# Turning x2 by a DRAM trip and a VectorE transpose, the FFN three tiles behind, and layer norm variances on ScalarE

**Profiler page.** The page is one execution under the profiler, slowest core; times in us unless marked ns, Lnnn a source line. Parts: engine busy times, 40 slices in busy tenths (PEclk is TensorE's granted clock), DMA queues, the critical chain, the costliest instruction groups (busy, mean ns, idle before and its releaser), DMA issues.

```text
span 2224.8 us, 34423 instructions
## 1 busy us (share of the span) xinstructions
PE 2169.7 (98%) x10176; PEld 1795.2 (81%) x10176; DVE 1819.1 (82%) x3388; ACT 829.1 (37%) x1623; POOL 1342.2 (60%) x1490
## 2 busy tenths in 40 slices
PE   6999999999999999999999999999999999999998
PEld 5877888888888888888888888888888888878886
DVE  6658888888888888887888888788888888888886
ACT  3353333434333343433334343333434343333422
POOL 4326656575765657575565757556575766657564
PEclk9999999999999999999999999999999999999999
DMA  6434434243433434343342434334243433424342
GB/s 208 158 103 133 121 109 137 95 141 99 127 113 114 131 94 141 99 128 113 115 130 94 141 99 128 112 115 130 94 141 99 129 111 119 131 94 140 96 133 86
DMA packets 284652, 267.19 MB, mean 120 GB/s; under 512 B 61008, under 2 KB 192336, under 8 KB 284624
## 3 DMA queue, kind: packets, MB, share of 16 engines
q1 hardware_dynamic: 284624, 266.84, 38.3%
HBM read 157.68 MB, written 109.05 MB: 120 GB/s over the span
## 4 chain that ended last, share of the span: by engine, by line
PE 81%; DVE 10%; issue 4%; POOL 2%; ACT 1%; DMA 0%; ACTq 0%; SPq 0%; DVEq 0%; POOLq 0%
PE bank L154 34%; PE bank L830 17%; PE bank L159 17%; PE bank L837 9%; PE bank L702 3%; PE bank L614 2%; DVE bd L557 2%; DVE area L645 1%; DVE area L901 1%; DVE row_max L906 1%; DVE bn L691 1%; POOL area L994 1%; DVE p_turned L921 1%; DVE row_sum L912 1%; DVE pT_lo L926 1%
## 5 line engine op out<-in xcount | busy, mean ns | idle before, releaser
L994 POOL TENSOR_TENSOR area<-area,row_max 128x256 f32<-128x256 f32 x512 | 303.9, 615 | 240.9 <-DVE row_max L906 236.2
L154 PE MATMUL bank<-M_hi,xT_hi 128*128 128x512 f32 x1024 | 410.9, 401 | 0.0
L830 PE MATMUL bank<-N_hi,pT_hi 128*128 128x512 f32 x1024 | 402.2, 393 | 0.2
L154 PE MATMUL bank<-M_lo,xT_hi 128*128 128x512 f32 x1024 | 400.7, 391 | 0.0
L830 PE MATMUL bank<-N_lo,pT_hi 128*128 128x512 f32 x1024 | 400.2, 391 | 0.0
L1001 POOL TENSOR_TENSOR area<-area,row_inv 128x512 f32<-128x512 f32 x256 | 326.7, 1276 | 97.2 <-DVE row_inv L915 97.2
L901 DVE SCALAR_TENSOR_TENSOR area<-bank,rs,area 128x512 f32<-128x512 f32 x256 | 192.1, 751 | 176.3 <-PE bank L159 174.2
L850 ACT ACTIVATE area<-area 128x512 f32<-128x512 f32 x256 | 162.1, 633 | 427.1 <-POOL area L994 427.0
L1006 POOL TENSOR_TENSOR rs<-var,minus_half 128x1 f32<-128x1 f32 x128 | 70.5, 551 | 347.8 <-DVE var L698 347.8
L159 PE MATMUL bank<-M_hi,xT_lo 128*128 128x512 f32 x1024 | 274.5, 390 | 3.9 <-POOL xT_lo L724 3.9
L837 PE MATMUL bank<-N_hi,pT_lo 128*128 128x512 f32 x1024 | 276.0, 391 | 1.2 <-DVE pT_lo L926 1.2
(11 more groups left out here) (127 smaller groups left out, 4123.8 us busy)
## 6 DMA issues: line engine op xcount, KB each, us to landing
p_scratch<-area SPq DMA_DIRECT2D x256, 256.0 KB, 2.0
p_moved<-p_scratch SPq DMA_DIRECT2D x1024, 64.0 KB, 2.1
area<-x_dram SPq DMA_DIRECT2D x128, 256.0 KB, 2.7
area<-x_turned_dram SPq DMA_DIRECT2D x128, 256.0 KB, 2.8
y_dram<-area SPq DMA_DIRECT2D x128, 256.0 KB, 2.1
kv_scratch<-area SPq DMA_DIRECT2D x32, 256.0 KB, 2.4
area<-kv_scratch SPq DMA_DIRECT2D x32, 256.0 KB, 3.6
area<-wkv_dram SPq DMA_DIRECT2D x5, 512.0 KB, 4.5
```

What stands on the lines that cost most here:

```text
L154: mm = eng.matmul(ps, sh, mv, start=(n == 0), stop=False)
L830: pe.matmul(O_ps[:], pT_hi[:, k * P:(k + 1) * P], n_cols(mv, k), start=(k == 0 and mv is N_hi), stop=False)
L994: last = pool.tensor_tensor(s, s, row.to_broadcast([P, 2, 4, J2]), ALU.subtract)
```

**Timings so far.**

- median of 3 runs: 2228.66 us (2227.68 to 2231.72)
- the profiled execution's own time: 2226.84 us
- its span in the profile: 2224.8 us
- PE busy (matmuls): 2169.7 us, 98%
- DVE (VectorE) busy: 1819.1 us, 82%
- POOL (GpSimd) busy: 1342.2 us, 60%
- ACT (ScalarE) busy: 829.1 us, 37%
- chain that ended last: PE 81%, DVE 10%, issue 4%, POOL 2%, ACT 1%
- granted TensorE clock, mean: 0.995 of full speed

**Reference program.**

```python
x = x + xattn(ctx, layernorm(x), fside, fside, ...)     # no weights in this layernorm
x = x + tanh(layernorm(x) @ W @ aux1 @ aux2 + bias)

def xattn(x, latents, shift, scale, ln1_w, ln1_b, ln2_w, ln2_b, Wq, Wkv, Wout):
    xn = layernorm(x) * ln1_w + ln1_b                   # the context
    ln = layernorm(latents) * ln2_w + ln2_b             # the rows of x
    q = ln @ Wq
    k, v = split(xn @ Wkv)                              # 16 heads of 64
    q = q * (1 + scale) + shift                         # per batch and head
    return softmax(q @ k.T / 8) @ v @ Wout
```

**Change tried.** x2 no longer goes through TensorE. SyncE writes it to a DRAM scratch and reads it back with four strided reads, and VectorE transposes it in blocks of 32 x 32 into `turned`, one 512-column buffer that it shares with both halves of the probabilities. The FFN of a tile moves one slot later, so x buffers grow from four to eight, and the rows of the FFN weight are put in the matching order on the host. The high and low parts of x2 are made from SBUF. Both layer norms' statistics move from VectorE (three instructions) to ScalarE (four: a sum, its mean negated, a sum of squared differences, the scaled variance; the two wide ones write their unused output to PSUM). The order of instructions within a slot changes on VectorE, ScalarE and GpSimd. Setup tiles move into the shared area, and the prologue and the epilogue are adjusted. The core of the diff:

```diff
-RING = 4
+RING = 8
...
+    x2_scratch = nc.dram_tensor("x2_scratch", (2, P, D), F32, kind="Internal").ap()
...
-        def layernorm_stats(dve, src, bn, mv, var, s_bn_, s_ag_, s_var_, s_rs_, u, mul, add, between=None):
-            dve.bn_stats(bn[:], src).then_inc(s_bn_, 1)
-            dve.wait_ge(s_bn_, u + 1)
-            if between:
-                between()
-            dve.bn_aggr(mv[:], bn[:]).then_inc(s_ag_, 1)
-            dve.wait_ge(s_ag_, u + 1)
-            at_least(dve, s_rs_, u)
-            dve.tensor_scalar(var[:], mv[:, 1:2], mul, add, ALU.mult, ALU.add).then_inc(s_var_, 1)
-
-        def turn(pe, ps, src, s):
-            for k in range(4):
-                tr = pe.transpose(ps[:, k * P:(k + 1) * P], src[:, k * P:(k + 1) * P], ident[:])
-            tr.then_inc(s, 1)
-
-        def ln1_stats(dve, u, r, between=None):
-            x_loaded(dve, u, r)
-
-            layernorm_stats(dve, xr[r], bn1, mv1, var1, s_bn1, s_ag1, s_var1, s_rs1, u, 1.0 + EPS,
-                            EPS * EPS, between)
+        def layernorm_stats(act, src, st, var, eps, s_sum, s_mean, s_sq, s_var, s_rs, u, mul):
+            act.activation(junk_ps[:], src, ACT.Identity, accum_out=st[:, 0:1]).then_inc(s_sum, 1)
+            act.wait_ge(s_sum, u + 1)
+            act.activation(st[:, 1:2], st[:, 0:1], ACT.Identity, scale=-1.0 / D).then_inc(s_mean, 1)
+            act.wait_ge(s_mean, u + 1)
+            act.activation(junk_ps[:], src, ACT.Square, bias=st[:, 1:2], accum_out=st[:, 2:3]).then_inc(s_sq, 1)
+            act.wait_ge(s_sq, u + 1)
+            at_least(act, s_rs, u)
+            act.activation(var[:], st[:, 2:3], ACT.Identity, bias=eps[:], scale=mul / D).then_inc(s_var, 1)
+
+        def ln1_stats(act, u, r):
+            x_loaded(act, u, r)
+
+            layernorm_stats(act, xr[r], st1, var1, eps1, s_xsum1, s_mean1, s_sq1, s_var1, s_rs1, u, 1.0 + EPS)
...
             fetch = not isinstance(t, int) or t + 2 < T
+            if has["x2"]:
+                sp.wait_ge(s_x2, t - 1)
+                sp.dma_start(x2_scratch[m % 2], xr[(m - 2) % RING]).then_inc(s_x2w, 16)
...
+            if has["x2"]:
+                sp.wait_ge(s_x2w, 16 * (t - 1))
+                for a in range(4):
+                    src = x2_scratch[m % 2].rearrange("(g r) (a c) -> a r g c", g=4, a=4)[a]
+                    dst = x2_moved[a * J2:(a + 1) * J2, :].rearrange("p (g c) -> p g c", g=4)
+                    sp.dma_start(dst, src).then_inc(s_x2r, 16)
...
-            def turn_x2():
-                pe.wait_ge(s_x2, t - 1)
-                at_least(pe, s_x2Tl, t - 2)
-                turn(pe, x2T_ps, xr[(m - 2) % RING], s_x2T)
-
...
-                    if q == 1 and has["chain"]:
-                        turn_x2()
...
             def chain():
-                pe.wait_ge(s_x2Th, t - 1)
-                at_least(pe, s_fb, t - 2)
+                pe.wait_ge(s_x2Th, t - 2)
+                at_least(pe, s_fb, t - 3)
                 st = lambda y, k: y[:, k * P:(k + 1) * P]
                 mo = lambda y, k: y[:, k * D:(k + 1) * D]
 
                 def before_lo():
                     if has["fold_m"]:
                         fold_m_pe(pe, t + 1, (0, 1), lambda c: pe.wait_ge(s_sb[c], t + 1))
-                    pe.wait_ge(s_x2Tl, t - 1)
+                    pe.wait_ge(s_x2Tl, t - 2)
                 passes(pe, F_ps[:], [(st(x2T_hi, k), st(x2T_lo, k), mo(W3_hi, k), mo(W3_lo, k)) for k in range(DC)],
                        before_lo).then_inc(s_f, 1)
...
-                act.copy(half_of(pT_hi, q), half_of(p_turned, q)).then_inc(s_pTh[q], 1)
-
-            if has["chain"]:
-                act.wait_ge(s_x2T, t - 1)
-                at_least(act, s_f, t - 2)
-                act.copy(x2T_hi[:], x2T_ps[:]).then_inc(s_x2Th, 1)
+                act.copy(half_of(pT_hi, q), turned[:]).then_inc(s_pTh[q], 1)
+
+            if has["ffn"]:
+                act.wait_ge(s_x2t, t - 2)
+                at_least(act, s_f, t - 3)
+                act.copy(x2T_hi[:], turned[:]).then_inc(s_x2Th, 1)
+            if has["x2"]:
+                act.wait_ge(s_x2, t - 1)
+                layernorm_stats(act, xr[(m - 2) % RING], st2, var2, eps2, s_xsum2, s_mean2, s_sq2, s_var2, s_rs2, t - 2, 1.0)
             if has["scores"]:
                 exp(0)
             if has["attn"]:
                 pT_hi_part(0)
             if has["following"]:
                 xT_split_hi(act, t + 1, (m + 1) % 2)
+                ln1_stats(act, t + 1, (m + 1) % RING)
...
             def turn_p(q):
                 dve.wait_ge(s_pr[q], 64 * t)
+                if q == 0 and has["ffn"]:
+                    dve.wait_ge(s_x2Tl, t - 2)
+                elif q == 0:
+                    at_least(dve, s_pTl[1], t - 1)
+                else:
+                    dve.wait_ge(s_pTl[0], t)
                 blocks = half_of(p_moved, q).rearrange("p (g k j) -> p k g j", g=4, j=J2)
-                dve.transpose(half_of(p_turned, q).rearrange("p (k g r) -> p k g r", k=4, g=4), blocks).then_inc(s_pt[q], 1)
+                dve.transpose(turned[:].rearrange("p (k g r) -> p k g r", k=4, g=4), blocks).then_inc(s_pt[q], 1)
 
             def pT_lo_part(q):
                 at_least(dve, s_o, t - 1)
                 dve.wait_ge(s_pTh[q], t)
-                dve.tensor_tensor(half_of(pT_lo, q), half_of(p_turned, q), half_of(pT_hi, q).bitcast(F32),
+                dve.tensor_tensor(half_of(pT_lo, q), turned[:], half_of(pT_hi, q).bitcast(F32),
                                   ALU.subtract).then_inc(s_pTl[q], 1)
 
-            if has["chain"]:
+            if has["ffn"]:
+                dve.wait_ge(s_x2r, 64 * (t - 2))
+                at_least(dve, s_pTl[1], min(t - 1, T) if isinstance(t, int) else t - 1)
+                blocks = x2_moved[:].rearrange("p (g k j) -> p k g j", g=4, j=J2)
+                dve.transpose(turned[:].rearrange("p (k g r) -> p k g r", k=4, g=4), blocks).then_inc(s_x2t, 1)
+            if has["x2"]:
                 dve.wait_ge(s_o, t - 1)
                 dve.tensor_tensor(xr[r2], O_ps[:], xr[r2], ALU.add).then_inc(s_x2, 1)
-                dve.wait_ge(s_x2, t - 1)
-                layernorm_stats(dve, xr[r2], bn2, mv2, var2, s_bn2, s_ag2, s_var2, s_rs2, t - 2, 1.0, EPS,
-                                (lambda: read_scores(0)) if has["scores"] else None)
-            elif has["scores"]:
+            if has["scores"]:
                 read_scores(0)
+            if has["ffn"]:
+                dve.wait_ge(s_x2Th, t - 2)
+                at_least(dve, s_f, t - 3)
+                dve.tensor_tensor(x2T_lo[:], turned[:], x2T_hi[:].bitcast(F32), ALU.subtract).then_inc(s_x2Tl, 1)
             if has["scores"]:
                 maximum(0)
             if has["attn"]:
                 turn_p(0)
-            if has["chain"]:
-                dve.wait_ge(s_x2Th, t - 1)
-                at_least(dve, s_f, t - 2)
-                dve.tensor_tensor(x2T_lo[:], x2T_ps[:], x2T_hi[:].bitcast(F32), ALU.subtract).then_inc(s_x2Tl, 1)
             if has["scores"]:
                 read_scores(1)
             if first:
                 maximum(1)
             if first:
                 fold_lo(dve, t, range(2, 8), *N_fold)
+            if has["attn"]:
+                pT_lo_part(0)
             if has["scores"]:
                 inverse_sums(0)
-            if has["attn"]:
-                pT_lo_part(0)
             if has["fold_m"]:
                 m_dve(dve, t + 1, range(2))
             if has["attn"]:
                 turn_p(1)
+            if ended(t, m):
+                dve.wait_ge(s_f, t - 2)
+                at_least(dve, s_y, t - 3)
+                dve.wait_ge(s_rs2, t - 2)
+                dve.scalar_tensor_tensor(out=hid, in0=F_ps[:], scalar=rs2[:, 0:1], in1=ffn_bias_row[:],
+                                         op0=ALU.mult, op1=ALU.add).then_inc(s_fb, 1)
             if has["scores"]:
                 inverse_sums(1)
             if has["fold_m"]:
                 m_dve(dve, t + 1, range(2, 4))
-            if has["following"]:
-                ln1_stats(dve, t + 1, (m + 1) % RING, (lambda: pT_lo_part(1)) if has["attn"] else None)
-            elif has["attn"]:
+            if has["attn"]:
                 pT_lo_part(1)
             if has["fold_m"]:
                 m_dve(dve, t + 1, range(4, 6))
             if has["fold_n"] and not first:
                 diag_lo(dve, s_vh, s_vp, t // 8)
...
-            if has["chain"]:
-                pool.wait_ge(s_var2, t - 1)
-                at_least(pool, s_fb, t - 2)
-                pool.tensor_tensor(rs2[:], var2[:], minus_half[:], ALU.pow).then_inc(s_rs2, 1)
             if has["scores"]:
                 subtract_maximum(0)
                 subtract_maximum(1)
             if has["following"]:
                 xT_split_lo(pool, t + 1, (m + 1) % 2)
                 pow1(pool, t + 1)
+            if has["x2"]:
+                pool.wait_ge(s_var2, t - 1)
+                at_least(pool, s_fb, t - 2)
```

(77 more changed lines are left out.)

26 lines of the change are left out of this document (8 added, 18 removed).

**Outcome.** Run time stayed within half a per cent, down by 0.22%.

The changed kernel takes 2224.34 us (median of 10 runs, 2221.75 to 2225.77) against 2229.18 us for the kernel before (10 runs). The ratio is 0.9978, 95% interval 0.9968 to 0.9987: faster, by about 5 us, a change clear of the noise but only about 0.2%, where 29 us had been forecast and 56 us of TensorE's time had been taken away.

A forecast was written before the change was run, and what follows sets the result against it. The prediction took TensorE, busy for 98% of the span, to bound the kernel. Removing transposes saves 56 us, ordinary slots give back 19 and fold slots 8: -29 us, so 2,200 us, range 2,165 to 2,262.

The forecast's parts named there:

- The x2 transposes cost 0.44 us of each tile: On TensorE: removing the four x2 transposes saves 0.35 + 0.09 = 0.44 us per tile, 56 us over 128 tiles.
- The cast slips and TensorE waits 0.2 us in an ordinary slot: Output product's second half: ScalarE's high-part cast slips 0.3 to 0.5 us, so TensorE waits about 0.2 us per ordinary slot.
- The size of the four instructions: ScalarE's layer norm 1 statistics, ahead of the second exponential: about 1.5 us, with waits between them 1.6 to 1.9 us.
- All six slots without a fold wait 0.2 us like the ordinary one, 96 x 0.2 = 19 us: Ordinary slots: TensorE waits about 0.2 us in each of 96, giving 19 us back.
- Slots that fold give back some 8 us: Slots with folds: they give back some 8 us, since ScalarE feeds the folds too.
- VectorE's relief is off the path: On VectorE: three instructions less for each norm against one transpose more, off the path, with no time counted.
- The sum: Whole kernel: -56 + 19 + 8 = -29 us, giving 2,200 us; chance of faster 0.61.

**Why the prediction was right in its main mechanism and wrong in its size.**

**The main cause.** The change takes 0.44 us of TensorE from each of 128 tiles, 56 us, and the kernel became only 5 us faster, 2224.3 us, because inside the batches 42 of the 56 us came back as waits, and another 12 us came on at the two ends. The waits inside the batches come from the layer norms' statistics on ScalarE. With the statistics of both norms left out the changed kernel took 2178.3 us, so 46 us are the price of these instructions where they stand (44 inside the batches, 2 at the start). For 31 of the 46 us it is shown that the place in ScalarE's queue costs and not the load: with layer norm 1's statistics moved, in six of eight slots, from ahead of the second exponential to behind the cast of the probabilities' second half, the kernel took 2193.5 us with the same work and ScalarE just as busy (60% of the span, 59% in the changed kernel). The other 15 us are not taken apart. The kernel with this move is 18 us longer in slots 7, 0 and 1 than the one without statistics, and no better place for them there was tried. Layer norm 2's statistics were never moved by themselves; in slots 2, 3 and 6 they cost nothing, since these are 13.60 us long with them, once layer norm 1's are moved, as without them.

**"The x2 transposes cost 0.44 us of each tile": right.** Ordinary slots ran at 14.07 us before and at 13.60 us in the kernels without the wait.

**"The cast slips and TensorE waits 0.2 us in an ordinary slot": right, in slots 2, 3 and 6, and in part by luck.** 13.80 us against 13.62 us is 0.18 us. The size of the four instructions was set too low, at 1.5 us of work and 1.6 to 1.9 us with the waits between them; it was 2.16 us of work, and the exponential behind them started 2.04 us after their first. How a slip of 0.3 to 0.5 us follows from 1.6 to 1.9 us was not worked out. ScalarE's idle time before the change was not one piece: 1.31 us of it lay ahead of the second exponential and 0.59 us ahead of the cast. In the kernel before:

```profile
1018.33 0.63 ACT L850 ACTIVATE area<-area 128x512 f32<-128x512 f32 x1 [1.31 <-POOL area L994]
```

The four instructions, in the kernel after:

```profile
L697 ACT ACTIVATE bank<-area,st 128x512 f32<-128x512 f32 x256 | 177.3, 693 | 8.4
...
L693 ACT ACTIVATE bank<-area 128x512 f32<-128x512 f32 x256 | 153.0, 598 | 113.9 <-DVE area L942 110.4 <-DMA area<-x_dram 3.4
...
L700 ACT ACTIVATE var<-st,eps 128x1 f32<-128x1 f32 x256 | 75.6, 295 | 8.3
...
L695 ACT ACTIVATE st<-st 128x1 f32<-128x1 f32 x256 | 52.0, 203 | 8.0
...
```

These are ScalarE's groups (busy us, mean ns). The one-column instructions took 203 and 295 ns where 150 had been worked out, and each wide one has an accumulator read of 0.19 us behind it that was not in the sum.

**"All six slots without a fold wait 0.2 us like the ordinary one, 96 x 0.2 = 19 us": the step that failed first.** Slots 4 and 5 had to fall from 28.14 to 27.26 us and rose to 28.81 us. Over the 16 batches the two took 23.7 us more than they should, against 6 us (32 x 0.2) in the sum. In slot 4 the next batch's keys are made ready, and VectorE makes the low part of their diagonal blocks (two instructions, the diagonal step). This is VectorE, GpSimd and ScalarE in the kernel after, from the end of slot 4 on:

```profile
1122.28 2.48 DVE L559 TENSOR_TENSOR bd<-area,bd 64x512 fp32r<-64x512 f32 x2 [0.67 <-ACT bd L569]
...
1122.47 1.72 POOL L720 TENSOR_TENSOR xT_lo<-area,xT_hi 128x512 fp32r<-128x512 f32 x1
...
1124.79 0.71 DVE L939 STREAM_TRANSPOSE turned<-x_moved 128x512 f32<-128x512 f32 x1
1125.42 0.65 DVE L942 TENSOR_TENSOR area<-bank,area 128x512 f32<-128x512 f32 x1
...
1126.90 1.29 POOL L554 TENSOR_TENSOR ku_lo<-area,ku_hi 128x512 fp32r<-128x512 f32 x1
1127.07 1.67 DVE L948 TENSOR_TENSOR x2T_lo<-turned,x2T_hi 128x512 fp32r<-128x512 f32 x1
...
1134.23 0.62 ACT L846 ACTIVATE area<-area 128x512 f32<-128x512 f32 x1
1134.76 0.60 ACT L851 CAST pT_hi<-turned 128x512 fp32r<-128x512 f32 x1
...
1135.41 0.50 PE L826 MATMUL bank<-N_hi,pT_hi 128*128 128x512 f32 x1 [0.51 <-ACT pT_hi L851]
...
```

The diagonal step, the transpose of x2 that is new there and the low part of x2 make VectorE late; ScalarE's statistics then come on top of that, and the second half waits 0.51 us, the first 0.27 us. With the diagonal step moved from slot 4 to slot 5 only 0.3 us per batch came back (28.47 us for the two slots, 2220.0 us in all), while 1.2 us did with layer norm 1's statistics behind the cast (27.57 us). So here too the place of the statistics is the largest part shown. The two causes do not simply add: with all statistics left out the two slots still took 27.96 us, 0.7 us above 27.26. In that kernel VectorE's low part of x2 stood behind a GpSimd instruction in slot 5 and took 1.81 us there, and 1.06 us in the kernel with 27.57 us, where in most slots it takes 0.68 us. That this wait for GpSimd is what is left fits these numbers but was not tested.

**"Slots that fold give back some 8 us": about right if slot 1 is taken with them, and a guess.** The 8 us had no sum behind them. Slots 7, 0 and 1 kept 10.5 of 20.7 us, which is 10.2 us given back; slots 7 and 0 alone gave back 16.9, and slot 1, counted in the forecast as ordinary, became 0.9 us shorter instead of 0.44. They are where the obvious repair fails. With the statistics behind the cast in every slot the kernel took 2219.6 us: in slot 7 TensorE stood idle for 1.81 us behind ScalarE's copies, so that the slot went from 25.16 to 26.2 us, and in 10 of 15 batches it then ran for some 3 us at half of its clock and the slot took 27.2 us. Nearly all the gain of the other slots was gone.

**The ends were not priced: the second step that failed.** The run behind the last x2 became 8.2 us longer and the start 3.5 us, 11.7 us in all, more than twice the measured gain, and the sum held nothing for them. The last x2 and the first FFN product of its tile, first in the kernel before:

```profile
2214.37 0.69 DVE L931 TENSOR_TENSOR area<-bank,area 128x512 f32<-128x512 f32 x1 [3.46 <-PE bank L837]
...
2216.45 0.50 PE L154 MATMUL bank<-W_hi,x2T_hi 128*128 128x512 f32 x1 [0.68 <-ACT x2T_hi L860]
```

and in the kernel after:

```profile
2204.17 0.69 DVE L942 TENSOR_TENSOR area<-bank,area 128x512 f32<-128x512 f32 x1
...
2210.30 0.71 DVE L939 STREAM_TRANSPOSE turned<-x_moved 128x512 f32<-128x512 f32 x1 [1.68 <-DMA x_moved<-x_scratch]
...
2211.72 0.79 PE L153 MATMUL bank<-W_hi,x2T_hi 128*128 128x512 f32 x1 [3.89 <-ACT x2T_hi L856]
2212.31 0.63 PE L153 MATMUL bank<-W_lo,x2T_hi 128*128 128x512 f32 x1
2212.74 0.63 PE L153 MATMUL bank<-W_hi,x2T_hi 128*128 128x512 f32 x1
...
```

and the window of it (window, length, busy of PE, PEld, DVE, ACT, POOL, then the granted clock, the DMA share and GB/s) this:

```profile
2212.00:2216.00 4.00, 4.00 (x10) 3.13 (x11) 0.39 (x1) 0.00 (x0) 0.00 (x0) 0.50 0.05 19
```

From x2 to its first product it was 2.08 us and is 7.55 us. TensorE waited 3.89 us for x2 to come back, and its products then started 0.43 us apart instead of 0.23, at half of full speed: from the first of the twelve to the last 4.9 us instead of 2.6. The two together are nearly the 8.2 us. This is read from the timelines, as no run took the trip alone away; but the statistics have no part in it, since without them the end is as long (18.6 us). The start belongs to the statistics and not to the trip: with the variances on VectorE and the trip kept the first x2 came 0.1 us later than before, not 3.5.

**"VectorE's relief is off the path": true of the changed kernel, and too weak.** Ordinary slots reach 13.60 us with VectorE's work unchanged. But with the variances back on VectorE and the trip kept the kernel took 2298.4 us, 3.2% more than before the change, and TensorE waited for VectorE's low part of the probabilities: with its instructions in that order VectorE does not carry the transpose and the statistics. Another order was not tried.

**The sum.** -56 + 42 inside the batches (8.3 in slots 2, 3 and 6, 23.7 in slots 4 and 5, 10.2 in slots 7, 0 and 1) + 12 at the ends makes -2 us for the two spans; the medians differ by 5 us. The forecast had 27 where 42 was measured, and nothing for the ends: 15 and 12 us short, all but 2 of its 29 us. "Faster" came true, by 0.22%, and with errors of that size the direction was right by luck as much as by the sum.

**What to carry to other kernels.**

When work moves to an engine with much idle time, price the place in its queue: find what that engine next hands to the bottleneck, and put the new block behind it, not ahead, where the slot's other work allows it. Read this slot by slot, since slots with extra work have other slack and may need another order; in this kernel the same move gained 31 us in six slots and, made in all eight, lost 26 of them again. And price the first and last tiles whenever a pipeline gets one stage deeper.

**What the runs showed of the hardware.**

- A low part of x2 made by VectorE from two SBUF operands took 0.68 us when GpSimd was quiet, 0.68 us too in 15 slots where a GpSimd instruction began 0.14 us behind it, and 1.67 us when it began itself 0.17 us behind a GpSimd subtraction (1126.90 to 1128.19); its version of before, which read PSUM, took 651 to 692 ns in every slot. The diagonal step took 2.48 us beside GpSimd, and 1.50 us in the same batch before. The Trainium skill, SBUF — State Buffer, section "SBUF: two separate sides", calls the port pair that VectorE and GpSimd share an exclusive lock, which a VectorE operation with two SBUF inputs takes against a GpSimd operation that reads SBUF, and "the other fully blocks". The trace agrees: 1128.19 to the end at 1128.74 is 0.55 us, a little under the 0.68 us of the operation alone. Two other kernels give the same 0.55 us behind the end of the same GpSimd instruction: begun 0.03 us behind its start the low part took 1.81 us (the kernel without statistics), begun 0.78 us behind it 1.06 us (layer norm 1's statistics moved in every slot).
- A sum along the row on ScalarE is two instructions in the trace, 0.60 us and an accumulator read of 0.19 us; one-column instructions took 203 ns, and 295 ns with a bias read from a column.
- With layer norm 1's statistics behind the cast in every slot, TensorE was idle for 1.81 us in each of 15 folds. In the fold looked at closely the granted clock was still 1.00 in the 1.2 us after that; in 10 of the 15 it then fell to 0.5 of full speed for some 3 us and the slot took 27.2 us, in 5 it did not fall and the slot took 26.2 us, against 25.16 us in the changed kernel, where TensorE's longest wait in the fold is 0.5 us. In the kernel before it fell in 2 of 15 folds, where TensorE's longest wait was 0.4 us, and cost 1.6 us each time.
